# Two cross-attention layers and an MLP on one core: bias row, half-bank handover, looks at the MLP weights and the MLP's first rows are all re-timed

### What is the reference?

```python
B, Q, S, D, H, K, F = 4, 512, 64, 512, 16, 128, 2048   # x: (B, Q, D), ctx: (B, S, D)
def _cross_attention(q_in, kv_in, ...):
    qh, kh, vh = heads(q_in @ wq + bq), heads(kv_in @ wk + bk), heads(kv_in @ wv + bv)
    kh = concat([kh, bias_k]);  vh = concat([vh, bias_v])        # one more key and value
    weights = softmax(einsum('bqhk,bthk->bhqt', qh, kh) / sqrt(K))
    return einsum('bhqt,bthk->bqhk', weights, vh).reshape(b, q_len, H * K) @ wo + bo
x = x + _cross_attention(layer_norm(x, ln1), ctx, layer 1 weights)
x = x + _cross_attention(layer_norm(x, ln2), ctx, layer 2 weights)
x = x + gelu(layer_norm(x, ln_mlp) @ w_fc1 + b_fc1) @ w_fc2 + b_fc2
```

### Which lines change?

It has six parts.

1. **Bias row.** GpSimd sums all 16 heads' parts of `crow` in the heads stage (before: 8 there, 8 behind the third row tile's 1/std in the values stage).
2. **Half banks.** `s_mhi` and `s_mlo` count halves of a bank: VectorE starts on chunks 0 and 1 when ScalarE has evicted these two, and TensorE refills them when VectorE is done with them. `m_scale(l, 1)` moves from ahead of the `m_lo` loop to ahead of head 6's, `m_scale(l, 0)` two pairs later.
3. **Looks.** The 16 loads go from ScalarE's queue to SP's, interleaved with the loads of Wv; VectorE takes 8 maxima in the heads stage (before: 4), 8 in the first four pairs of the values. The loads of `x` for batches 2 to 4 move behind the row transposes.
4. **First tile.** `tile_top(0)` stands ahead of the wait for the VW scale, `tile_top(1)` one VW group later.
5. **MLP's first rows** have buffers and semaphores of their own (`xh_m`, `xs_m`, in free VW blocks) and go through VectorE, GpSimd, ScalarE and SP at tiles 6 to 14 of layer 2, a quarter of the work at a time.
6. **MLP.** `w_hi` moves from GpSimd to ScalarE, in another order of blocks; the first second-weight load goes ahead of the last tile's transposes; `fc1` of the next batch's first blocks is issued ahead of `fc2` of the last one; later batches' rows take three f each (before: four), all before f = 12.

```diff
@@ tensor
-                if h >= 2:
-                    pe.wait_ge(s_mlo, n - 1)
                 for c in range(C):
+                    if h >= 2:
+                        pe.wait_ge(s_mlo, 2 * (n - 2) + c // 2 + 1)
                     last = t_.matmul(pairs[h % 2][:, c * BS:(c + 1) * BS], wqv_at(h)[:, c * P:(c + 1) * P], k_at(h),
...
-            for b in range(B):
-                if b:
-                    fc1(b, 0)
-                    fc1(b, 1)
-                    fc2(b, 0)
-                for f in range(1, FC):
-                    if f + 1 < FC:
-                        fc1(b, f + 1)
-                    fc2(b, f)
+            for n in range(1, B * FC):
+                if n + 1 < B * FC:
+                    fc1((n + 1) // FC, (n + 1) % FC)
+                fc2(n // FC, n % FC)
@@ vector
             def m_lo(l, h):
                 n = H * l + h
-                dve.wait_ge(s_mhi, n + 1)
                 for c in range(C):
+                    dve.wait_ge(s_mhi, 2 * n + c // 2 + 1)
...
-                last.then_inc(s_mlo, 1)
+                    if c % 2:
+                        last.then_inc(s_mlo, 1)
...
+            def norm_mlp(m):
+                dve.wait_ge(s_mrstd, m + 1)
+                if m == TPB:
+                    dve.wait_ge(s_xlo, ATT)
+                if m:
+                    dve.wait_ge(s_mxlo, m)
+                v.tensor_scalar(xh_m(m), x[:, m, :], mv_m[:, 0:1], rstd_m[:, 0:1], ALU.subtract,
+                                ALU.mult).then_inc(s_mxh, 1)
...
                 m_max(l, 1)
-                m_scale(l, 1)
                 for h in range(H):
+                    if h == GH - 2:
+                        m_scale(l, 1)
                     m_lo(l, h)
-                    if h % 4 == 3:
-                        look_mag(l, h // 4)
+                    if h % 2:
+                        look_mag(l, h // 2)
...
+                tile_top(base)
                 dve.wait_ge(s_gm, 4 + 3 * l)
...
-                tile_top(base)
                 vw_lo(l, 0)
                 tile_sums(base)
+                vw_lo(l, 1)
                 tile_top(base + 1)
-                vw_lo(l, 1)
...
+                    if late and q < TPB:
+                        if i % 2 == 0:
+                            stats_mlp(q)
+                        else:
+                            norm_mlp(q)
                     tile_sums(base + i)
...
-            probs_lo(MLP0 - 1)
+            w_lo(0)
             w_lo(1)
-            tile_out(MLP0 - 2)
-            for k in range(2, 2 * MLP_AHEAD):
+            w_lo(2)
+            probs_lo(ATT - 1)
+            tile_out(ATT - 2)
+            for k in range(MLP_AHEAD, 2 * MLP_AHEAD):
                 w_lo(k)
@@ gpsimd
-                for h in range(GH):
+                for h in range(H):
                     crow_part(l, h)
                 rstd_of(base)
...
                 rstd_of(base + 2)
-                for h in range(GH, H):
-                    crow_part(l, h)
                 all_max(4 + 3 * l, gm_layer(l) + 4, 3)
...
+                    if late and i % 2 == 0 and q > 0:
+                        lo_mlp(q - 1)
                     normalise(base + i)
+                    if late and q < TPB:
+                        if i % 2 == 0:
+                            rstd_mlp(q)
+                        else:
+                            affine_mlp(q)
@@ scalar
+            def w_hi(k):
+                landed, src, dst, col = w_block(k)
+                act.wait_ge(landed, 16)
...
+                a.activation(dst[:, 0], src, ACT.Copy, scale=up[:, col:col + 1]).then_inc(s_whi, 1)
@@ sync
+            def load_look(l, n):
+                if FC * l + n >= 2:
+                    sp.wait_ge(s_lookmag, FC * l + n - 1)
+                at = (l * FC + n) * BLK
+                sp.dma_start(look[:, n % 2], w12_d[:, at:at + BLK]).then_inc(s_look[n % 2], 16)
...
+                load_look(l, 0)
+                load_look(l, 1)
                 for j in range(J):
                     load_wv(l, j)
...
+                    load_look(l, j + 2)
+                for n in range(J + 2, FC):
+                    load_look(l, n)
...
+                        if i >= 8 and i % 2 == 0:
+                            turn_mlp((i - 8) // 2)
                         for n in range(WPARTS):
-                            if i == 10 + n:
+                            if i == 10 + n + n // 2:
                                 sp.wait_ge(s_pv, base + 2 * TPB + TPB * (n // 2))
```

More of the change, by code:

```diff
@@ L940, in _ @@
                             w_lo(k)
[L941 to L942 removed]
+                    if more and f % 3 == 0:
+                        norm_mlp(m)
                 for q in range(TPB):
```

307 lines of the change are left out of this document (149 added, 158 removed).

### What did one profiled run look like?

How to read it: one execution, slowest core, us unless ns; L and a number is a source line. 1 busy time by engine, 2 the same in 40 slices (tenths; PEclk the granted TensorE clock), 3 DMA queues, 4 the chain that set the end, 5 groups by cost and what they waited for, 6 DMA issues and landing times.

```text
span 1016.1 us, 11644 instructions
## 1 busy us (share of the span) xinstructions
PE 927.8 (91%) x4164; PEld 479.2 (47%) x4164; DVE 655.1 (64%) x1019; ACT 280.2 (28%) x500; POOL 403.1 (40%) x431
## 2 busy tenths in 40 slices
PE   7988948999999989957999998469999999999998
PEld 6767612444445767812444443124444444444443
DVE  5865768898986877849798986666853334333112
ACT  1472136222322166216322222201111121111111
POOL 0140722444451051342354455576853443433111
PEclk9999979999999999979999999779999999999999
DMA  9736302344877523502235465530011002001001
GB/s 330 284 125 228 84 10 39 59 80 82 179 164 218 177 94 113 146 0 42 42 73 98 80 155 145 150 98 11 11 28 46 11 11 63 11 11 52 1 1 41
DMA packets 147068, 91.29 MB, mean 90 GB/s; under 512 B 120386, under 2 KB 120514, under 8 KB 145988
## 3 DMA queue, kind: packets, MB, share of 16 engines
q1 hardware_dynamic: 142404, 82.17, 31.5%
q10 hardware_dynamic: 4608, 8.39, 2.6%
HBM read 56.99 MB, written 4.19 MB: 60 GB/s over the span
## 4 chain that ended last, share of the span: by engine, by line
PE 58%; issue 12%; POOL 11%; DVE 11%; DMA 4%; ACT 3%; SPq 0%; DVEq 0%; POOLq 0%; ACTq 0%
PE pair L1023 13%; PE acc L1043 13%; PE kvp L1058 12%; PE pair L1073 11%; PE pair L986 3%; DMA ls<-w_dram 3%; PE kvp L966 3%; DVE mreg L718 2%; POOL crow L433 2%; ACT mreg L549 2%; POOL mreg L440 1%; DVE vreg L749 1%; POOL x L417 1%; POOL ph L427 1%; PE pair L1004 1%
## 5 line engine op out<-in xcount | busy, mean ns | idle before, releaser
L936 DVE SCALAR_TENSOR_TENSOR qk_bias<-qk_bias,up 128x512 f16<-128x512 f32 x64 | 78.3, 1223 | 195.6 <-POOL qk_bias L513 195.6
L1073 PE MATMUL pair<-mreg,qk_bias 128*128 128x512 f16 x768 | 178.7, 383 | 7.8 <-DVE qk_bias L936 7.8
L1023 PE MATMUL pair<-mreg,hT 128*128 128x512 f16 x768 | 170.6, 379 | 1.1 <-issue 1.1
L1043 PE MATMUL acc<-vreg,pt_hi 128*128 128x512 f16 x512 | 120.4, 390 | 17.0 <-DMA pt_hi<-ph 17.0
L1058 PE MATMUL kvp<-mreg,vreg 128*128 128x512 f16 x576 | 131.7, 379 | 0.0
L1073 PEld LDWEIGHTS pair<-mreg,qk_bias 128*128 128x128 f16 x768 | 74.8, 99 | 102.1 <-DVE qk_bias L936 12.8
L1023 PEld LDWEIGHTS pair<-mreg,hT 128*128 128x128 f16 x768 | 75.0, 98 | 92.7 <-issue 2.7
L417 POOL TENSOR_TENSOR x<-x,crow 128x512 f32<-128x512 f32 x48 | 63.1, 1323 | 133.3 <-DVE xh L742 113.4
L654 ACT ACTIVATE qk_bias<-kvp,vec,dn_f 128x512 f32<-128x512 f32 x64 | 49.7, 777 | 225.2 <-PE kvp L1058 224.7
L513 POOL TENSOR_SCALAR qk_bias<-qk_bias,up 128x512 f16<-128x512 f32 x64 | 46.6, 728 | 161.9 <-ACT qk_bias L654 161.4
L1043 PEld LDWEIGHTS acc<-vreg,pt_hi 128*128 128x128 f16 x512 | 50.9, 100 | 81.9 <-DMA pt_hi<-ph 19.0
(11 more groups left out here) (91 smaller groups left out, 1221.4 us busy)
## 6 DMA issues: line engine op xcount, KB each, us to landing
vreg<-weights_dram SPq DMA_DIRECT2D x48, 512.0 KB, 5.7
mreg<-weights_dram SPq DMA_DIRECT2D x16, 512.0 KB, 5.5
ls<-w_dram ACTq DMA_DIRECT2D x32, 256.0 KB, 3.0
x<-x_dram SPq DMA_DIRECT2D x4, 1024.0 KB, 12.0
vreg<-w_dram SPq DMA_DIRECT2D x4, 1024.0 KB, 5.4
mreg<-w_dram SPq DMA_DIRECT2D x4, 1024.0 KB, 8.1
y_dram<-x SPq DMA_DIRECT2D x16, 256.0 KB, 2.1
ls<-ctxT_dram SPq DMA_DIRECT2D x2, 512.0 KB, 4.0
```

The source lines that it names most:

```text
L936: v.scalar_tensor_tensor(gh[:, f % 2, 1], g32[:, f % 2], up[:, UP_G:UP_G + 1], gh[:, f % 2, 0], ALU.mult, ALU.subtract).then_inc(s_g, 1)
L1023: last = t_.matmul(pairs[slot][:, grp * BLK:(grp + 1) * BLK], hT[:, slot, half * C + c, :], m16[:, grp * GH:(grp + 1) * GH, b, c, mhalf, : ...
L1043: last = t_.matmul(acc[slot][:], pt_lo[:, j, :] if half else pt_hi[:, slot, j, :], v16[:, b, j, vhalf], start=(j == 0 and half + vhalf == ...
L1073: last = t_.matmul(pairs[q // 2][:, (q % 2) * BLK:(q % 2 + 1) * BLK], gh[:, f % 2, half, q * P:(q + 1) * P], w[:, whalf], start=(f == 0 an ...
```

### How fast was the old version?

| | |
|---|---|
| median of 3 runs | 1017.58 us (1015.65 to 1018.79) |
| profiled execution, own time | 1017.91 us |
| its span, first to last instruction | 1016.1 us |
| TensorE busy | 927.8 us (91%) |
| VectorE, GpSimd, ScalarE busy | 655.1, 403.1, 280.2 us |
| granted TensorE clock, mean | 0.973 |

### Did it help?

The edit saved 7.2% of the run time.

The changed kernel takes 943.63 us in the median (943.08 to 947.97, 4 runs), beside 1017.17 us for the kernel before: a ratio of 0.9283, 95% interval 0.9256 to 0.9311. The forecast was 939, the range 927 to 957. The profiled execution is the longest of the four, 947.97 us with a span of 946.2; it is set against the one of before (1017.91) first, and the 4.4 us that it has over the other three are taken up with the experiments.

What follows compares the result with a forecast made beforehand. Waits bound each stage: the heads' ring of banks, `gm` behind the bias row, late transposes at the seam. Gains of 13.4 + 35.6 + 28.4 + 1.5 = 78.9 from 1017.9 gave 939 us, range 927 to 957.

Steps and rivals of the forecast that it cites:

- Heads: Heads stages: half-bank handover takes the TensorE, ScalarE, VectorE ring below TensorE's 4.32 us per two heads; gain 13.4 us.
- first rival: Heads stage: the handover gives nothing, 0.5 us per layer remains of 6.7, time 951 us; chance 0.13.
- stall of the scale: Heads stage: the second group's scale, 1.7 us on VectorE, now stands inside the loop; charged 1.2 us.
- Values and VW: First value product to attention, each layer: bias row off the path, 73.2 us after; gains 21.0 and 14.6, together 35.6.
- second rival: Values stage: looks land late in SP's queue, the scale comes 8 us later in each layer, 955 us; chance 0.10.
- slower case: Looks on SP's queue: beyond a landing of 12.4 us the kernel is slower, at 13 about 1027 us; chance 0.02.
- MLP: MLP batch seams: the idle 0.75 us goes three times, less lo halves delayed some 0.25 each; gain 1.5 us.
- No stall at batch seams above 0.5: MLP, where one batch follows another: a sign that would show the forecast true, no stall above 0.5 us.
- The seam: Layer 2's tile 14 logits to the third fc1: 71.7 us falls to 43.3, lag of 1.5 included; gain 28.4.
- VectorE's lag: Layer 2's attention: the MLP's first rows get in VectorE's way; charged 1.5 us at the seam, bounds nothing and 7.
- third rival: Layer 2's attention: VectorE becomes the limit through the MLP's rows, 7 to 11 us late, 945 to 948; chance 0.12.
- The rule weighed in the prediction: VectorE and GpSimd share locked ports, the second instruction waits for the first; for all four instructions per row, 5.5 us more.

Runs made afterwards that it cites:

- seventh run: The changed kernel with whole banks handed over in the heads stage, as before, the scale staying inside the loop; 958.37 us, 0.9420.
- fifth run: The changed kernel with the bias row split again, 8 parts in the heads stage and 8 behind the values stage's third 1/std; 961.35 us, 0.9453.
- sixth run: The changed kernel with the first tile's work behind the VW scale again, the bias row as changed; 943.64 us, 0.9276.
- twelfth run: The changed kernel with the looks back on ScalarE's queue, 4 maxima in the heads and 12 in the values; 944.10 us, 0.9263.
- first profile: The profiled execution of the changed kernel in its first measurement, the longest of four; 947.97 us.
- second profile: The profiled execution when the changed kernel was run once more, unchanged; 942.36 us, with that measurement at 943.53 us, 0.9281.
- second run: The changed kernel with a row tile's statistics and 1/std behind the Gelu halves of the same f in the MLP; 936.42 us, 0.9211.
- eighth run: The changed kernel with GpSimd's scale and offset of the MLP's first four row tiles cut to one column; 941.13 us, 0.9256.

### Why was the prediction right, and where it was not?

- **Heads**: right. 12.6 to 12.7 of 13.4; undoing the halves costs 14.8 in the seventh run (958.37 - 943.53), as the ring there is 5.41, a little longer than the old 5.3. The first rival (handover gives nothing) is refuted. The stall of the scale was charged at 1.2 and measured 1.67 and 1.07, in another execution 2.04.
- **Values and VW**: right, in each time of the rebuilt stage, and the bias row is what it hung on: undone alone, it costs 9 us a layer (fifth run). Two things the sum did not say. The first tile's new place brings nothing once the bias row is whole (sixth run). And the sum set layer 1's value products at layer 2's 27.7 us, without a step that takes away the 6.2 by which they were longer. They did become that short; the looks' queue was not the reason (twelfth run), and which part of the change was stays open. The second rival, looks that land late, did not occur: VectorE waited for them 1.9 us at the longest, within its slack. Nor did the slower case.
- **MLP**: 1.1 of 1.5, but that is luck, as it did not come by the steps forecast. "No stall at batch seams above 0.5" missed: two of 1.60. The step that failed is "VectorE's four outputs and a row's statistics now stand ahead of the next lo half, some 0.25 each". It looked at VectorE alone; GpSimd's 1/std waits for these statistics, and its hi half stands behind it. The third batch seam, behind which no rows are left to prepare, has no wait. The batch seams together lost some 0.5 us instead of gaining 1.5. What made up for it was not in the sum: two waits in the first batch before (0.42 and 0.30, some 1.0 with what goes with them) and 0.46 of lower clock behind the first `fc2` are not in this stretch any more.
- **The seam**: the mechanism was right in the main, its size was not: 43.3 forecast, 51.8 in the first profile, 46.5 in the second. The first `fc2` was forecast to wait 2.8 and waited 4.59 in both, through the same overlooked 1/std; the second run shows it by taking it away. The wait stood at its full size, 4.58, in the profile of before. The lower clock behind a wait was left out of the sum, although showed 0.84 and the earlier trace rows an `attend` of 6.57 us behind a wait of 11.61: it cost 2.5 and 1.4 in the first profile, 1.5 in the second. And the chain of transposes was worked out for the last tile alone, where it held: `attend(15)` does not wait. For tile 14 nothing but VectorE's lag was charged, and "a transpose of some 3.2" took 4.1 and 6.15 there, behind a load of 1024 KB that stands just ahead of it in the rows of SP's queue shown with the change. Of the first profile's 8.5 us too many, the first `fc2`'s wait has 1.8, the clock 3.9 and the wait of `attend(14)` 2.6 (4.11 where 1.5 were charged): 8.3. No run undoes the parts that make up the seam one by one (the rows' own buffers, `w_hi` on ScalarE, the order of the loads), so which of them brings its 20 to 25 us of gain is argued from the rows and not shown.
- **The third rival**, VectorE as the limit of layer 2's attention, is half true. VectorE's lag at tile 14 is real, and the eighth run takes all of its wait away. In the other eight traces with the load in its place this wait is 1.18 to 2.55 and once 4.11, where 1.5 were charged. One sign of being wrong that the prediction named did show: TensorE waits for `pt_hi` in tiles 8 to 15, at tile 14. At tiles 8 to 13 it does not: the loss at an odd tile is caught up at the next.
- **The range**: its lower end is a little off. The bounds of both values stages alone give 927; with heads without a stall as well, 2.4 more, it is 925.

The rule weighed in the prediction can now be followed instruction by instruction. In the rows of tile 14, GpSimd's product (572.17 to 573.44) covers `ntop`, which takes 0.72 and ends at 573.47; VectorE's subtraction (573.51, 1.23) runs at its usual length and GpSimd's sum (573.52) takes 2.34 instead of 1.27; then `probs_lo` (574.65) takes 2.30 instead of 1.22 and ends 1.1 after the sum. Whichever came second waited for the other to end. That agrees with the Trainium skill, "SBUF — State Buffer", section "SBUF: two separate sides", by which the two engines' shared ports are under an exclusive lock: a VectorE instruction in a 2-port mode, or with two inputs in SBUF, and a GpSimd instruction that reads SBUF exclude each other, and the one that starts second is blocked for the whole of the first. What a row's scale and offset cost VectorE was not the whole of GpSimd's time, as that rival had it, but 1.6 us (0.55 and 1.08); the row's lo half costs some 0.9 more at an even tile (a 128x16 addition that took 1.09 instead of 0.18 at 560.04). Up to tile 13 all of it is inside the slack.

### What carries over to other kernels?

Where an instruction that feeds the bottleneck shares its engine with background work, follow the background work's own inputs: a 1/std of 0.55 us, which waited for statistics on another engine and stood ahead of a half whose input was ready, cost 6.3 us of waits at three places (second run). With the halves first, the overlapped batches ran without a wait at their seams. The wait at the first of these places could be read in the profile of before: a wait that the change does not touch goes into the sum at its measured length. A late wait costs more than its length when the clock falls behind it (2.5 and 1.4 us here), so a sum of waits needs a row for that.

Parts of a change are not to be credited by what they are meant to do: both the bias row and the first tile's new place were to take the wait for `gm` off the path, and only undoing each by itself told that the one is worth 9 us a layer and the other, with the first in place, nothing.

### What was not expected of the hardware?

- Behind the wait of 4.6 us at the first `fc2` the next twelve matmuls took 4.24 to 5.30 us in every run that had the wait, and 2.76 behind one of 1.50. Behind waits of 4.11 and 2.55 at `attend(14)` its sixteen took 5.03 and 5.31, behind waits up to 1.95 they took 3.63. Behind the wait of 3.02 in VW the next eight took 1.94 to 3.56, and the stage was 73.1 us with either: where the group was short, TensorE waited for VectorE the longer behind it (1.36 and 0.52 in layer 2 of the second profile, instead of 0.41). The lower clock cost nothing there.
- A transpose of 256 KB issued 1.9 to 2.8 us behind a 1024 KB load on the same queue took 4.1 to 6.15 us, with 4.1 and 6.15 in two executions of the same kernel; without the load it took 3.1 in each of four traces. Between those two executions this came to about 3.5 us, 2.1 of landing and 1.4 of the lower clock behind the longer wait.
